# Two layers of cross-attention and feed-forward: tensors at multiples of 64 bytes, and layer 0's start and scores in another form

## The chip, the cores and the metric

The kernel runs on one core of one Trainium2 chip. The metric is the device time of one execution in microseconds (us). TensorE (PE) multiplies, its weight loads are shown as PEld; VectorE (DVE), ScalarE (ACT) and GpSimd (POOL) do the rest; SyncE (SP) issues most transfers.

## What is computed

`x` is (2, 2048, 512) in float32, the context (2, 154, 512). Four stages add to `x` in turn: cross-attention with 16 heads of 32 (layer 0), a feed-forward with gates and a top-8 choice of experts, cross-attention with 16 heads of 64 (layer 1), and a feed-forward whose hidden layer passes two butterfly transforms.

```python
def _L0_xattn_ref(queries, keys, values, w_q, b_q, w_k, b_k, w_v, b_v, w_o, b_o):
    q = _split_heads(queries @ w_q.T + b_q)
    k = _split_heads(keys @ w_k.T + b_k)
    v = _split_heads(values @ w_v.T + b_v)
    scores = jnp.einsum('bhqd,bhkd->bhqk', q, k) / jnp.sqrt(jnp.asarray(D_K, q.dtype))
    weights = jax.nn.softmax(scores, axis=-1)
    attn = jnp.einsum('bhqk,bhkd->bhqd', weights, v)
    ...
x = x + _L0_xattn_ref(_layernorm(x, axis=-1), ctx_1024, ctx_1024, ...)
x = x + _L0_ffn_ref(_layernorm(x, axis=-1), ...)
x = x + _L1_xattn_ref(_layernorm(x, axis=-1), ctx_1024, ...)
x = x + _L1_ffn_ref(_layernorm(x, axis=-1), ...)
```

## The kernel before

The 4096 rows are worked in 8 blocks of 512 (4 tiles of 128). Four programs follow each other: `attention(layer 0)`, `ffn0`, `attention(layer 1)`, `ffn1`. A product that wants precision is split in a high and a low part and done as three matmuls (`split_product`, L173 to L178; its matmuls all read L177 in the profile). Such operands are tiles of type F32R with a leading 2: in `ffn0` the rows `xnT_s[0]` (the tile `both_xnT`) for even blocks and `xnT_s[1]` (`ff_xnT_s`) for odd ones, the weights `w1_s` and `w2_s`, the hidden values `hid_s`; in `ffn1` the rows `both_last_xnT`, the weights `both_wexp` (the first four pieces), `ff_wexp` and `ff_wcon`, the hidden values `both_room`; in `attention` the rows `xnT_s`, the weights `wq_s`, `wo_s`, `w2_s`, the outputs `oT_s`.

Tensors in SBUF are allocated one behind another, in stacks that are freed together; each begins at the next multiple of 32 bytes. Every tensor's bytes for one partition are those of its shape behind the first number.

`attention` divides a block into 16 units `u`: a group `g` of 4 heads by a tile `t` of rows. For each unit: `scores` (L884 to L897) into one of two sets of PSUM banks (`score[u % 2]`, two banks each), the maximum on VectorE (`top`, L1253), four exponentials on ScalarE (L1046), `turn` (transposes of the probabilities, L905, drained at L1051), `turn_tail` (the last 26 keys of each head, L915, drained at L1060), `weigh` (times the values, L927), `normalise` on VectorE (L1262, L1264). The engines each run the same list of units. TensorE's list for unit u is: scores(u+2), turn(u), weigh(u-1), the fill work, turn_tail(u). ScalarE's: drain of turn(u), exponentials(u+2), the drains of the fill work, drain of the tail. VectorE's: maximum(u+2), normalise(u-1), statistics of the next rows, the drains of the fill work. scores(u+2) waits until the exponentials of u are done (`exp_done`), weigh(u-1) until the tail of u-1 is copied.

Fill work (`FILLS`, `PHASE_OF`, `FIRST_FILLS`, `fills(b, k)`) is what else the block needs, at fixed units k of block b: `xt` transposes the next rows, `q` makes queries, `ot` transposes outputs, `out` multiplies them with wo, and in blocks 2, 5, 6 and 7 of layer 0 the pieces of the butterfly matrices. All fill products go through two banks, `acc0` and `acc1`, in turn.

Layer 0 has dk = 32, so four heads fill the 128 partitions of a key bank. In `kz` the keys stand twice (`PAIR = (2, 1)`): for the pair j of each 64 rows, once with the second head's rows zeroed and once with the first's, by `half_mask` and `half_bias`; each product of 64 rows with 308 columns then gives two heads.

The start of layer 0 runs through the list `first` (keys `k` L764, values `v` part 0 L777, the transposed rows `xt` L793, values part 1, three of four `q`), then scores(0) and scores(1), then `late`: values part 2 and the folded keys `fold` (L784), which the routing of the next stage needs. VectorE and ScalarE drain the keys first and take the rows' statistics then. GpSimd begins at once with `mixing_matrices`: four butterfly matrices (the first from 4 x 7 passes, 88 passes in all), each pass a load of 512 KB (`at_bw`, queue q0) and four operations (L188 to L192).

## Time and profile before

| what | us |
|---|---|
| median of 3 runs | 4464.97 |
| lowest and highest | 4462.58, 4466.27 |
| profiled execution | 4466.64 |
| its span from first to last instruction | 4464.9 |
| layer 0's attention, start to 733.1 | 733.1 |
| first feed-forward, to the first unit of layer 1 at 2842.6 | 2109.5 |
| layer 1's attention, to 3668.7 | 826.1 |
| last feed-forward | 796.2 |

The page sums busy times by engine and by group of instructions; a busy TensorE is not one at its peak, since matmuls overlap. So the length of a matmul in a stream is read from groups of the same count, or from stretches. [...]

### The profile page before, as it was taken

What the parts mean: (1) busy time and instruction counts of PE and PEld (TensorE: products, weight loads), DVE (VectorE), ACT (ScalarE), POOL (GpSimd) and SP (SyncE); (2) the same over time, 40 slices, a digit from 0 to 9 for tenths busy, and PEclk for the clock granted to TensorE, in tenths of its full rate; (3) what the DMA queues carried; (4) which work ended last, traced back from release to release, by engine and by line L of the source; (5) the groups of instructions that cost most, each with busy time, mean ns of one, the idle gap of its engine ahead of it and who ended that gap; (6) DMA issues with size and microseconds to landing.
All of it is one profiled execution on the core that took longest, in us unless ns stands there. A gap on an engine that the chain in (4) does not pass through costs nothing. (4 is left out here: it accounts for less than half of the span.)

```text
span 4464.9 us, 59524 instructions
## 1 busy us (share of the span) xinstructions
PE 4282.5 (96%) x21688; PEld 3455.8 (77%) x21688; DVE 2212.9 (50%) x5593; ACT 1536.6 (34%) x3176; POOL 446.5 (10%) x495
## 2 busy tenths in 40 slices
PE   6999998999999999999999999899999998999999
PEld 4767766778888888888888887677777777888887
DVE  3434464787666666666666662334434442222222
ACT  3565554242221212121221211444444442222322
POOL 8888600000000000000000000000000000000000
PEclk7999999999999999999999999899999999999999
DMA  7675735766464646545464665200100015010000
GB/s 194 153 203 133 236 117 212 252 229 237 155 205 152 202 171 197 184 153 208 153 204 145 204 219 167 67 18 29 39 31 29 29 38 189 28 56 28 28 28 38
DMA packets 189068, 598.30 MB, mean 134 GB/s; under 512 B 27912, under 2 KB 40408, under 8 KB 161036
## 3 DMA queue, kind: packets, MB, share of 16 engines
q1 hardware_dynamic: 174860, 544.56, 35.6%
q0 software_dynamic: 13952, 50.34, 5.2%
q8 instruction: 160, 2.62, 0.2%
q14 instruction: 96, 0.79, 0.1%
HBM read 486.76 MB, written 107.10 MB: 133 GB/s over the span
## 5 line engine op out<-in xcount | busy, mean ns | idle before, releaser
L177 PE MATMUL ff_acc<-ff_w_s,ff_hid_s 128*128 128x512 f32 x3072 | 755.8, 395 | 0.0
L177 PEld LDWEIGHTS ff_acc<-ff_w_s,ff_hid_s 128*128 128x128 f32 x3072 | 569.7, 189 | 118.6
L177 PE MATMUL ff_work<-both_xnT,ff_w_s 128*128 128x512 f32 x2304 | 562.8, 397 | 12.3 <-DVE ff_w_s L1797 12.3
L177 PE MATMUL ff_work<-ff_xnT_s,ff_w_s 128*128 128x512 f32 x2304 | 543.4, 389 | 0.5 <-issue 0.5
L177 PEld LDWEIGHTS ff_work<-both_xnT,ff_w_s 128*128 128x128 f32 x2304 | 434.8, 189 | 117.6 <-DVE ff_w_s L1797 12.7
L177 PEld LDWEIGHTS ff_work<-ff_xnT_s,ff_w_s 128*128 128x128 f32 x2304 | 432.4, 188 | 90.9 <-issue 1.3
L1807 DVE TENSOR_TENSOR ff_hid_s<-ff_hid,ff_hid_s 128x512 fp32r<-128x512 f32 x256 | 177.0, 691 | 610.6 <-ACT ff_hid_s L1719 610.3
L177 PE MATMUL ff_acc<-ff_wcon,both_room 128*128 128x512 f32 x1536 | 378.3, 395 | 0.0
L927 PE MATMUL at_mixed<-at_v,at_ptS 128*128 128x66 f32 (+5 forms) x2560 | 329.7, 277 | 21.9 <-ACT at_ptS L1060 21.9
L1742 ACT ACTIVATE ff_silu<-ff_work,ff_bg 128x512 f32<-128x512 f32 x128 | 88.2, 689 | 748.9 <-PE ff_work L177 748.8
L927 PEld LDWEIGHTS at_mixed<-at_v,at_ptS 128*128 128x128 f32 (+1 forms) x2560 | 323.1, 200 | 27.3 <-ACT at_ptS L1060 27.3
L2106 DVE TENSOR_TENSOR both_room<-both_act,both_room 128x512 fp32r<-128x512 f32 x128 | 88.7, 693 | 511.3 <-ACT both_room L2069 511.0
L177 PEld LDWEIGHTS ff_acc<-ff_wcon,both_room 128*128 128x128 f32 x1536 | 287.4, 188 | 69.3
L1255 DVE TENSOR_REDUCE at_mx<-at_score 128x4 f32<-128x616 f32 x256 | 202.9, 793 | 270.7 <-PE at_score L895 269.3
L1046 ACT ACTIVATE at_probs<-at_score,at_mx 128x154 f32<-128x154 f32 x1024 | 315.5, 396 | 45.4 <-DVE at_mx L1255 41.8
L177 PE MATMUL ff_work<-both_last_xnT,ff_wexp 128*128 128x512 f32 x1152 | 284.5, 396 | 0.0
L177 PEld LDWEIGHTS ff_work<-both_last_xnT,ff_wexp 128*128 128x128 f32 x1152 | 216.4, 188 | 52.5
L1742 ACT ACTIVATE ff_silu<-ff_work 128x512 f32<-128x512 f32 x128 | 76.6, 598 | 516.8 <-PE ff_work L177 516.8
L2064 ACT ACTIVATE both_act<-ff_work,ff_bh 128x512 f32<-128x512 f32 x128 | 88.0, 688 | 462.2 <-PE ff_work L177 462.1
L1051 ACT COPY at_ptS<-at_pt 128x512 f32<-128x512 f32 x256 | 150.3, 587 | 186.4 <-PE at_pt L905 185.9
L895 PE MATMUL at_score<-at_kz,at_qT 64*128 64x154 f32 (+1 forms) x1536 | 210.4, 380 | 0.0
L177 PE MATMUL at_acc<-at_xnT_s,both_wq_s 128*128 128x512 f32 x768 | 191.6, 400 | 12.1 <-DVE both_oT_s L1206 12.1
(261 smaller groups left out, 5899.9 us busy)
## 6 DMA issues: line engine op xcount, KB each, us to landing
ff_w_s<-scratch_w1s SPq DMA_DIRECT2D x112, 1024.0 KB, 4.8
ff_w_s<-scratch_w2s SPq DMA_DIRECT2D x224, 512.0 KB, 3.6
ff_w_s<-scratch_w1s SPq DMA_DIRECT2D x112, 512.0 KB, 4.1
at_bw<-in_up_w POOLq DMA_DIRECT2D x44, 512.0 KB, 5.7
at_bw<-in_down_w POOLq DMA_DIRECT2D x44, 512.0 KB, 6.2
scratch_w1s<-ff_w_s SPq DMA_DIRECT2D x16, 1024.0 KB, 4.9
scratch_w2s<-ff_w_s SPq DMA_DIRECT2D x32, 512.0 KB, 5.1
both_xin<-scratch_x SPq DMA_DIRECT2D x9, 1024.0 KB, 4.9
```

The lines of the kernel that those rows point to most:

```text
L177: last = pe.matmul(out, lhsT(x), rhs(y), start=start and k == 0, stop=stop and k == 2)
L895: last = pe.matmul(score[u % 2][:, r, spot * CTX:(spot + PAIR[layer]) * CTX], qT[rows, f, t * P:(t + 1) * P], kz[rows, f, :, :], start=Tru ...
L927: last = pe.matmul(sums[:, j * VW:(j + heads) * VW], ptS[u % 2][0:n, k, :], v[0:n, FIRST_OF[k]:FIRST_OF[k] + heads, g, :], start=k == 1, s ...
L1046: act.activation(probs[u % 3][:, j, :], score[u % 2][:, r, spot * CTX:(spot + 1) * CTX], ACT.Exp, bias=mx[:, u % 2, 2 * r + spot:2 * r + s ...
L1051: act.copy(ptS[u % 2][:, 0:GH, :], pt[:, :].rearrange("p (j k) -> p j k", j=GH)).then_inc(z["pt_copied"], 1)
L1255: dve.tensor_reduce(mx[:, u % 2, :].rearrange("p (r q) -> p r q", r=2), sc, AX.X, ALU.max, negate=True).then_inc(z["top_ready"], 1)
L1742: act.activation(silu[u % 2][:, :], work[at["first", u] % 4][:, :], ACT.Silu, bias=bias).then_inc(z["silu_done"], 1)
L1807: dve.tensor_tensor(hid_s[u % 4][:, 1, :], hid[u % 2][:, :], hid_s[u % 4][:, 0, :].bitcast(F32), ALU.subtract).then_inc(z["hid_ready"], 1)
L2064: act.activation(act_out[i % 2][:, :], work.buf(i)[:, :], ACT.Gelu, bias=bh[:, i:i + 1]).then_inc(work.free(i), 1)
L2106: dve.tensor_tensor(h[:, 1, :], act_out[i % 2][:, :], h[:, 0, :].bitcast(F32), ALU.subtract).then_inc(z["hid_ready"], 1)
```

## The change

`place` allocates a tensor and, where its bytes for a partition leave 1 to 32 over when divided by 64, an unused one of 32 bytes behind it, so that the next begins at a multiple of 64. The small tiles of `choice_room` in the first feed-forward are left as they were, `share` uses the memory of `best2`, and the masks of the keys are gone. After it all the F32R tiles of `split_product` begin at multiples of 64.

```diff
+def place(stack, nc, name, shape, dt=F32):
+
+    t = stack.enter_context(nc.sbuf_tensor(name, shape, dt))
+    if 0 < 4 * math.prod(shape[1:]) % 64 <= 32:
+        stack.enter_context(nc.sbuf_tensor(name + "_rest", [P, 8], F32))
+    return t
...
-        sb = lambda name, shape, dt=F32: ctx.enter_context(nc.sbuf_tensor(f"{pre}_{name}", shape, dt))
+        sb = lambda name, shape, dt=F32: place(ctx, nc, f"{pre}_{name}", shape, dt)
...
-PAIR = (2, 1)
+ROWS = (4, 2)
...
-        kz = sb("kz", [P, FT, PAIR[layer], CTX])
+        kz = sb("kz", [P, FT, CTX])
...
-        score = [ps(f"score{i}", [P, 2, 512]) for i in range(2)]
-        head_at = lambda j: (j // 2, j % 2) if layer == 0 else (j % 2, j // 2)
+        R, SETS = ROWS[layer], 4 // ROWS[layer]
+        score = [ps(f"score{i}", [P, R, 512]) for i in range(SETS)]
+        head_at = lambda j: (j % R, j // R)
...
-                    if u >= 2:
-                        pe.wait_ge(z["exp_done"], (u - 1) * GH)
+                    if u >= SETS:
+                        pe.wait_ge(z["exp_done"], (u - SETS + 1) * GH)
                     for f in range(g * CG, (g + 1) * CG):
-                        for r in range(2):
-                            rows, spot = slice(64 * r, 64 * (r + 1)), f % CG
-                            last = pe.matmul(score[u % 2][:, r, spot * CTX:(spot + PAIR[layer]) * CTX],
-                                             qT[rows, f, t * P:(t + 1) * P], kz[rows, f, :, :], start=True, stop=True)
+                        for r in range(R):
+                            rows, spot = slice(dk * r, dk * (r + 1)), f % CG
+                            last = pe.matmul(score[u % SETS][:, r, spot * CTX:(spot + 1) * CTX],
+                                             qT[rows, f, t * P:(t + 1) * P], kz[rows, f, :], start=True, stop=True)
...
-                        if u + 2 < ALL:
+                        if u + 2 < ALL and layer:
                             scores(u + 2)
                         if u < ALL:
                             turn(u)
+                        if u + 2 < ALL and not layer:
+                            scores(u + 2)
```

The layer 0 keys are drained once per bank, with `bk` added, where masks made two. Layer 1 keeps its form of scores. At the start of layer 0:

```diff
-    late = values(2) + ([] if layer else [("fold", 0, c) for c in range(DC)])
+    late = values(2) if layer else []
...
+LATER_FOLD = (2, 4, 6, 8)
+    def later(b, k):
+
+        if layer or b:
+            return []
+        return [("v", 0, v_at(2, 0))] if k == 1 else [("fold", 0, LATER_FOLD.index(k))] if k in LATER_FOLD else []
...
 (SyncE)
+                    sp.dma_start(xin[:, :, :], rows_of(x_in[0])).then_inc(z["x_loaded"], 16)
                     for c in range(DC):
                         sp.dma_start(ctx_k[:, c, :, :], a["ctxT"][:, c * P:(c + 1) * P, :].rearrange("b p s -> p b s")).then_inc(z["ctx_loaded"], 16)
...
 (ScalarE)
+                    deviations_of(0)
+                    rows_normalised(0, range(TILES))
                     for what in first[:FT]:
                         drain(*what)
-                    deviations_of(0)
-                    rows_normalised(0, range(TILES))
...
 (VectorE)
+                    rows_statistics(0, range(TILES))
+                    rows_shift(0)
                     for what in first[:FT]:
                         drain(*what)
-                    rows_statistics(0, range(TILES))
-                    rows_shift(0)
...
 (GpSimd)
+                    pool.wait_ge(z["wv_loaded0"], 16)
+                    pool.wait_ge(z["raw1"], 16)
                     mixing_matrices(pool, a, s, z, ident, by, bw, bt)
```

SyncE's list keeps its order otherwise: behind the values' part 2 (`v_done`, 3) stand the stores of the values and the loads of wo, which ScalarE splits in units 2 and 3 of block 0.

TensorE's rows from the first scores (L895) on, before; L777 is a value product, L784 a fold, L905 turn, L177 here a query product, L915 the tail, L927 weigh:

```order
L895 MATMUL at_score<-at_kz,at_qT 128x308 x4
L777 MATMUL at_acc<-at_wv,both_ctx_k 128x512 x4
L784 MATMUL at_acc<-both_keyz,at_wqT 128x128 x16
L895 MATMUL at_score<-at_kz,at_qT 128x308 x2
L905 MATMUL at_pt<-at_ident,at_probs 128x128 x4
L177 MATMUL at_acc<-at_xnT_s,at_wq_s 128x512 x12
L915 MATMUL at_mixed<-at_ident,at_probs 104x128
L895 MATMUL at_score<-at_kz,at_qT 128x308 x2
L905 MATMUL at_pt<-at_ident,at_probs 128x128 x4
L927 MATMUL at_mixed<-at_v,at_ptS 128x66 x2
```

The same place in the changed kernel, where L917 is scores, L927 turn, L188 the query product, L937 the tail, L949 weigh, L799 the value product:

```order
L917 MATMUL at_score<-at_kz,at_qT 128x154 x8
L927 MATMUL at_pt<-at_ident,at_probs 128x128 x4
L917 MATMUL at_score<-at_kz,at_qT 128x154 x4
L188 MATMUL at_acc<-at_xnT_s,at_wq_s 128x512 x12
L937 MATMUL at_mixed<-at_ident,at_probs 104x128
L927 MATMUL at_pt<-at_ident,at_probs 128x128 x4
L917 MATMUL at_score<-at_kz,at_qT 128x154 x4
L949 MATMUL at_mixed<-at_v,at_ptS 128x66 x2
L949 MATMUL at_mixed<-at_v,at_ptS 128x33
L949 MATMUL at_mixed<-at_v,at_ptS 128x66
L949 MATMUL at_mixed<-at_v,at_ptS 128x33
L799 MATMUL at_acc<-at_wv,both_ctx_k 128x512 x4
```

Scores now stand behind turn, four matmuls for two, and the value product behind the first weigh.

VectorE's rows at the start of layer 0, before (L1182 drains keys, L1143 takes statistics, L1154 makes the shift, L1160 splits wq):

```order
L1182 TENSOR_SCALAR both_kz_next<-at_acc,at_half_mask,at_half_bias 128x154 x8
L1143 BN_STATS at_stats<-at_xin 128x6 x4
L1147 BN_AGGR at_mv<-at_stats 128x2 x4
L1152 RECIPROCAL at_rstd<-at_std 128x4
L1154 SCALAR_TENSOR_TENSOR at_shift<-at_mv,at_rstd 128x4
L1194 TENSOR_TENSOR both_vm<-at_acc,both_bv 128x16x32
L1160 TENSOR_TENSOR at_wq_s<-both_wq,at_wq_s 128x1024 x2
```

And in the changed kernel (L1157 statistics, L1168 shift, L1196 keys, L1174 wq):

```order
L1157 BN_STATS at_stats<-at_xin 128x6 x4
L1161 BN_AGGR at_mv<-at_stats 128x2 x4
L1166 RECIPROCAL at_rstd<-at_std 128x4
L1168 SCALAR_TENSOR_TENSOR at_shift<-at_mv,at_rstd 128x4
L1196 TENSOR_SCALAR both_kz_next<-at_acc,at_bk 128x154 x4
L1208 TENSOR_TENSOR both_vm<-at_acc,both_bv 128x16x32
L1174 TENSOR_TENSOR at_wq_s<-both_wq,at_wq_s 128x1024 x2
```

The statistics moved ahead of the keys, whose drains are four where there were eight.

## Rows read from the trace of the kernel before

**Rows 1.** The page: busy times, and two groups (busy, mean ns, idle before).

```profile
PE 4282.5 (96%) x21688; PEld 3455.8 (77%) x21688; DVE 2212.9 (50%) x5593; ACT 1536.6 (34%) x3176; POOL 446.5 (10%) x495
...
L177 PE MATMUL ff_work<-both_xnT,ff_w_s 128*128 128x512 f32 x2304 | 562.8, 397 | 12.3 <-DVE ff_w_s L1797 12.3
...
L177 PE MATMUL ff_work<-ff_xnT_s,ff_w_s 128*128 128x512 f32 x2304 | 543.4, 389 | 0.5 <-issue 0.5
```

**Rows 2.** Stretches: length; PE, PEld, DVE, ACT, POOL busy; clock, DMA share, GB/s.

```profile
0.00:59.52 59.52, 32.30 (x100) 20.14 (x100) 17.02 (x30) 14.80 (x24) 45.00 (x58) 0.89 0.74 209
59.52:149.15 89.63, 79.76 (x424) 59.45 (x424) 38.93 (x75) 51.81 (x131) 76.54 (x80) 0.79 0.63 153
149.15:224.33 75.18, 71.18 (x437) 54.90 (x438) 32.55 (x70) 43.20 (x115) 62.85 (x69) 0.95 0.63 167
```

**Rows 3.** Instructions by tile: count, ns min/median/max, first and last start.

```profile
L177 PE MATMUL ff_work<-both_last_xnT,ff_wexp x1152: 392/396/397, 3745.6 to 4447.4; 128*128 128x512 f32 x192
...
L177 PE MATMUL ff_work<-both_last_xnT,both_wexp x384: 387/389/763, 3726.4 to 4380.3; 128*128 128x512 f32 x192
...
L177 PE MATMUL ff_acc<-ff_wcon,both_room x1536: 391/396/484, 3737.2 to 4457.6; 128*128 128x512 f32 x192
...
L177 PE MATMUL at_acc<-at_xnT_s,both_wq_s x768: 389/396/497, 2816.6 to 3590.7; 128*128 128x512 f32 x192
...
L177 PE MATMUL at_acc<-at_w_s,at_xnT_s x384: 390/393/505, 2980.5 to 3714.0; 128*128 128x512 f32 x192
```

**Rows 4.** Stretches of two blocks of the first feed-forward, columns as in rows 2.

```profile
1280.16:1533.67 253.51, 251.44 (x1157) 205.49 (x1155) 163.71 (x479) 56.84 (x89) 0.00 (x0) 1.00 0.53 180
1533.67:1782.31 248.64, 246.71 (x1156) 205.66 (x1157) 162.36 (x477) 55.75 (x88) 0.00 (x0) 1.00 0.55 181
```

**Rows 5.** Time line, unit 9 of block 1 in layer 0: start, us, what, idle before.

```profile
194.17 0.79 PE L895 MATMUL at_score<-at_kz,at_qT 64*128 64x308 f32 x4
...
194.89 0.66 PE L905 MATMUL at_pt<-at_ident,at_probs 128*128 128x128 f32 x4
...
195.01 0.80 DVE L1255 TENSOR_REDUCE at_mx<-at_score 128x4 f32<-128x616 f32 x1
...
196.06 1.24 ACT L1046 ACTIVATE at_probs<-at_score,at_mx 128x154 f32<-128x154 f32 x4
...
197.16 0.61 ACT L1012 CAST at_xnT_s<-at_acc 128x512 fp32r<-128x512 f32 x1
...
197.63 0.63 ACT L1019 CAST at_oT_s<-at_acc 128x512 fp32r<-128x512 f32 x1
...
198.11 0.32 ACT L1060 COPY at_ptS<-at_mixed 104x128 f32<-104x128 f32 x1
```

**Rows 6.** Time line, a block of scores in layer 1.

```profile
3305.21 0.80 PE L895 MATMUL at_score<-at_kz,at_qT 64*128 64x154 f32 x8
...
3305.94 0.33 PE L905 MATMUL at_pt<-at_ident,at_probs 128*128 128x128 f32 x1
```

**Rows 7.** Time line, a unit of layer 0 without other work.

```profile
209.46 0.32 PE L915 MATMUL at_mixed<-at_ident,at_probs 128*104 128x128 f32 x1 [0.60 <-DVE at_o L1264]
```

**Rows 8.** Time line of the start.

```profile
15.69 7.30 PE L764 MATMUL at_acc<-both_ctx_k,at_wk 128*128 128x308 f32 x16 [15.69 <-DMA at_wk<-in_wkT]
...
29.41 2.46 DVE L1143 BATCH_NORM_STATS2 at_stats<-at_xin 128x6 f32<-128x512 f32 x4
...
36.20 1.94 PE L793 MATMUL at_acc<-at_ident,at_xin 128*128 128x128 f32 x8 [4.96 <-issue]
...
37.30 5.61 DVE L1160 TENSOR_TENSOR at_wq_s<-both_wq,at_wq_s 128x1024 fp32r<-128x1024 f32 x2 [3.56 <-ACT at_wq_s L974]
...
43.66 1.94 PE L793 MATMUL at_acc<-at_ident,at_xin 128*128 128x128 f32 x8 [5.52 <-DVE at_xnT_s L1202]
```

**Rows 9.** DMA queue q0 up to 60 us: packets, MB, share of 16 engines.

```profile
q0 software_dynamic: 1527, 5.53, 38.3%
```

**Rows 10.** A stretch of block 0, columns as in rows 2.

```profile
79.62:117.17 37.55, 32.45 (x133) 24.42 (x130) 13.89 (x30) 20.57 (x48) 32.07 (x33) 0.50 0.53 122
```

More of the change, by code:

```diff
@@ L14 @@
 from contextlib import ExitStack
+import math
 F32 = mybir.dt.float32
@@ L2136, in sb @@
     def sb(stack, name, shape, dt=F32):
-        return stack.enter_context(nc.sbuf_tensor(f"both_{name}", shape, dt))
+        return place(stack, nc, f"both_{name}", shape, dt)
     with ExitStack() as third:
```

87 lines of the change are left out of this document (40 added, 47 removed).

## The prediction, made before the changed kernel ran

> **What bounds the kernel now.** I read the page first, then the stages with busy time by engine, then the time line where a stage is not full. On the page TensorE is busy for 4282.5 of 4464.9 us [rows 1], so a change must either shorten its own work or fill its holes. The stage view says where holes are [rows 2]: until the first scores at 59.52 us TensorE works 32.30 us; block 0 of layer 0 (59.52 to 149.15, with a granted clock of 0.79) is busy 79.76 of 89.63 us; block 1 is 71.18 of 75.18. Behind that, in the two blocks of the first feed-forward that [rows 4] shows, TensorE is busy 251.44 of 253.51 us and 246.71 of 248.64 us: there every nanosecond of a matmul counts, and no other engine comes near.
>
> **Addresses.** [...] By the declared sizes, in the kernel before, `ff0`'s weights `w1_s`, `w2_s`, its `hid_s` and `xnT_s1`, `ff1`'s `wexp` and `wcon`, layer 1's `wo_s`, `xnT_s`, `w2_s`, and layer 0's `oT_s` leave 32 over when divided by 64; the tiles with the prefix `both_` and layer 0's `xnT_s`, `wq_s`, `wo_s` leave 0. The page has an experiment ready made: `ff0` takes its rows from `both_xnT` (0) in even blocks and `ff_xnT_s` (32) in odd ones, against the same weights (32). 2304 matmuls each, 562.8 against 543.4 us [rows 1]: 8.4 ns apiece. In [rows 4] the block with unlike remainders is 253.51 us, the next one 248.64. The same in `ff1`: against the rows in `both_last_xnT` (0), weights in `both_wexp` (0) give a median of 389 ns, weights in `ff_wexp` (32) 396 ns; `ff_wcon` (32) with `both_room` (0) 396 ns [rows 3]. So what costs is a moving and a stationary operand with unlike remainders, about 7 ns of a 128x512 matmul, and the change makes all alike. Pairs that become alike: `both_xnT`/`w_s` 2304 matmuls, `ff_wcon`/`room` 1536, `last_xnT`/`ff_wexp` 1152, `both_wq_s` 768, all at 396 where 389 is to be had [rows 1, 3]: 5760 x 7 ns = 40.3 us. `both_oT_s`/`at_wo_s`, 768, and layer 0's output product, 384, have no row here; at 6 ns, a little less than the others, they are 6.9 us. The first block of the first feed-forward also starts up and splits its weights on VectorE, so I take 1 off. **Term 1: -46 us.**
> Two readings stand against it. The output product of layer 1, `at_w_s`/`at_xnT_s`, has 32 in both and still reads 393 [rows 3]. And by the sizes the fast pairs lie apart by exact multiples of 8192 bytes, this slow one by 128 over a multiple of 512, while the pairs that the change mends come to lie 64 or 192 over one. The bounds are therefore 0 and -46. I take -46, because the pairs that share their remainder are the fast ones in the large groups; the other end is the first rival.
>
> **The score product of layer 0.** Before, a unit (128 rows, four heads) takes two products on 64 rows each with 308 key columns, half of them zeros; now four on 32 rows with 154. The block of scores takes 0.72 us (from 194.17 to 194.89, [rows 5]). [...] Layer 1 has pairs on 64 rows with 154 columns, four passes: 0.73 us for the x8 that start at 3305.21, up to the transposes at 3305.94 [rows 6], and 4 x 0.128 + 0.2 agrees. Four strips side by side make it 2 x 0.128 + 0.2 = 0.46: 0.26 us less a unit. No row shows four strips side by side; the ends are all four at once (0.46) and two at a time, which is layer 1's 0.73, no gain. I take 0.47, nearer to the first, since two strips already start within the same pass.
> [...]
> In units without other work (the one from 207.16 to 210.42, 3.26 us) TensorE waits 0.60 us for the normalised output [rows 7], but scores stand in that same ring (scores, weighing, normalising, tail, next transposes), so they too gain 0.25.
>
> **The single set of score banks.** [...] scores(u+2) now waits until exp(u+1) is done, and they are issued after the transposes of u, not before: the maximum on VectorE, which ran under the transposes, now starts later. Chain from the start of scores, durations from [rows 5]: 0.6 until they are seen, 0.80 maximum, 1.24 exponentials: 2.7 us, and the next scores come 3.0 us later in the lightest unit. It fits. On ScalarE the tail copy (0.32) is queued behind the exponentials and the casts of the fill work, and the weighing on TensorE waits for it. With one cast (0.5 us of its own, as from 197.16 to 197.63) the chain is 3.3 to 3.4 us from scores to weighing, TensorE's way 3.5. With two (transposed rows and outputs, units 9 and 10 of a block) it is 3.85 against 3.6: these two lose what they had to gain and some 0.4 us more. The sum for a block: 14 x 0.25 - 0.4 = 3.1 us; seven blocks, of which two have units bound by first_rows or loads: **term 2: -20 us** (0 to -30).
>
> **The start.** Now: keys from 15.69, the values; the statistics of the rows only at 29.41, behind the key drains on VectorE, so the rows are normalised at 36 and TensorE turns them at 36.20, having waited 5.0 us; then the two subtractions that split wq, from 37.30, take 5.61 us, and TensorE waits until 43.66 for the next turn, 5.5 us; scores at 59.52 [rows 8]. After: rows come first by DMA, the statistics run while keys are multiplied, both waits for them go (-5). GpSimd's butterflies, and their loads on q0, which took 38.3% of the DMA engines' time up to 60 us [rows 9], start only when wq has landed. The rows add 1 MB ahead of wk, the absent 512 KB loads take as much away, so keys start at 12 to 16 us; the split of wq costs between 1.1 us (its 1024 columns at the rate of other subtractions, 0.69 us for 512, is 1.3) and 2.8 us each, as GpSimd has begun or not: -3. One key activation and one copy per bank where there were two: -1. Less of the stretch at half clock and earlier loads: -4. **Term 3: -13 us** (-6 to -18).
> **Block 0.** The third value product (3.7 us) and the folded keys (4.7) go from ahead of it into units 1 and 2, 4, 6, 8. They still run on TensorE; in unit 4, where it waits for the next rows, a fold is free: -1. The scores gain 14 x 0.25 = -3.5. Against that: scores(1) now waits for exp(0), and scores(2) for exp(1): +2. And SyncE holds wo's loads behind the third value product, so they leave some 15 us later against ScalarE's use of wo in unit 2: a wait of about 4 us: +4. The granted clock was 0.50 from 79.62 to 117.17, where TensorE did 32.45 us of work in 37.55 [rows 10]; I let half of that stretch's loss (some 8 of 16 us) return, as folds now fill those units: -5 with a wide margin. **Term 4: -4 us** (-14 to +8).
> The later start of GpSimd (about 18 us) moves its matrices. It is busy for 446.5 us in all, at 76.54 us in each 89.63 [rows 1, 2], so until some 530 us; the first matrix is 28 of its 88 passes, done near 175 and now near 193 us, while block 2, which needs it in its fourth unit, begins at 224 - 13 - 4 - 3: no wait, or a small one. Smaller key stores and loads are hidden.
>
> **Sum.** -46 - 20 - 13 - 4 = -83 on the span of 4464.9: 4382. The profiled execution took 4466.64, 1.7 more than both its span and the median of 4464.97; that median stands for the whole, so the forecast is 4382.
>
> **Rivals.** *Remainders are not what matters.* The fast pairs lie at whole multiples of a larger step, 64 or 192 bytes beside it is as bad as 32, and [rows 3]'s `at_w_s` shows that a shared remainder is not enough. Then term 1 is 0: 4465 - 37 = 4428 (4408 to 4445), and the change's first item does nothing. [...]
> *Two strips at a time.* The score block stays at 0.72 us; with one set of banks term 2 becomes about +3: 4405, with the first rival 4451.
> *Slower.* TensorE's clock. Scores wait for the exponentials of the unit before, light units leave TensorE idle more often, and the granted clock falls to half as it did from 79.62 to 117.17 [rows 10]. A block has 71.18 us of TensorE work [rows 2]; at half clock it costs up to 65 more. It decides the case when more than one whole block, or a sixth of all units, runs so: two blocks give 4382 + 130 = 4512. Against it: in block 1 units of 3.26 us with 0.6 of waiting kept a clock of 0.95.
>
> **Chances.** The sum as it stands, 4382 (own range 4362 to 4404): 0.45. Remainders don't matter, 4428: 0.33. Two strips at a time: 0.10. Slower by the clock or the single set: 0.06. The start gives nothing, otherwise as forecast or as the first rival: 0.06. The range 4362 to 4440 leaves out the last cases' ends. A measurement of this kernel can tell some 0.2% (9 us) from no change: faster 0.90, within 0.04, slower 0.06.
>
> **What would show it.** Term 1: blocks of the first feed-forward all near 248.6 us and medians of 389 for `both_xnT`, `ff_wexp`, `ff_wcon`; were they 396, the first rival holds. Term 2: 0.46 us between the start of scores and the next product, light units of 3.0, units 9 and 10 at 3.4 to 3.8. Term 3: first scores near 46 us, no wait of TensorE for rows. Term 4: block 1 begins near 132 us, a wait for wo on ScalarE in unit 2. A clock below 0.9 in blocks 1 to 7 would make the prediction wrong.

## The result, and the profile after

The changed kernel takes 4428.73 us (median of 5 runs, 4420.91 to 4440.09), the kernel before in the same session 4464.97 (4462.15 to 4471.82): a ratio of 0.9923, 95% interval 0.9911 to 0.9935, or 29 to 40 us. The forecast was 4382; the time lies inside the range and on the number of the first rival, 4428. The profiled execution was a long one, 4440.09, with a span of 4438.3 us, 26.6 less than before. All parts below are made against that span.

The page, and the stretches that answer to [rows 1] and [rows 2] (same columns):

```profile
PE 4248.5 (96%) x22200; PEld 3469.2 (78%) x22200; DVE 2208.9 (50%) x5587; ACT 1532.6 (35%) x3171; POOL 444.9 (10%) x495
...
L188 PE MATMUL ff_work<-both_xnT,ff_w_s 128*128 128x512 f32 x2304 | 554.4, 394 | 12.2 <-DVE ff_w_s L1814 12.2
L188 PE MATMUL ff_work<-ff_xnT_s,ff_w_s 128*128 128x512 f32 x2304 | 543.4, 389 | 1.0 <-issue 1.0
```

```profile
0.00:48.12 48.12, 30.95 (x101) 19.19 (x101) 14.99 (x24) 11.88 (x19) 23.19 (x34) 0.89 0.71 208
48.12:130.08 81.96, 67.44 (x495) 54.72 (x494) 39.59 (x74) 50.91 (x130) 69.64 (x75) 0.85 0.60 158
130.08:201.43 71.35, 67.80 (x502) 55.87 (x500) 30.74 (x70) 43.10 (x116) 60.08 (x65) 0.95 0.60 163
```

The start, block 0 and block 1 are 11.4, 7.7 and 3.8 us shorter: 22.9 of the 26.6 that the span lost. TensorE's own work is 34 us less while the span is 26.6 less, so some of the gain came back as waiting. And `both_xnT` against `w_s` is at 394 ns, not at the 389 of the other rows. The two blocks that answer to [rows 4], and three tiles that answer to [rows 3]:

```profile
1260.13:1511.48 251.35, 249.17 (x1158) 205.38 (x1156) 163.76 (x479) 56.87 (x89) 0.00 (x0) 1.00 0.54 181
1511.48:1762.02 250.54, 248.27 (x1157) 206.86 (x1157) 162.66 (x477) 55.74 (x88) 0.00 (x0) 0.99 0.55 180
```

```profile
L188 PE MATMUL ff_work<-both_last_xnT,ff_wexp x1152: 391/394/398, 3721.2 to 4420.1; 128*128 128x512 f32 x192
...
L188 PE MATMUL ff_acc<-ff_wcon,both_room x1536: 387/394/482, 3712.9 to 4430.1; 128*128 128x512 f32 x192
...
L188 PE MATMUL at_acc<-at_w_s,at_xnT_s x384: 388/392/501, 2959.0 to 3689.6; 128*128 128x512 f32 x192
```

The block on `both_xnT` went from 253.51 to 251.35, not to 248.6, and the one on `ff_xnT_s`, whose operands had kept their distance, from 248.64 to 250.54. The second difference does not come from the length of the matmuls: those of `ff_xnT_s` start 226.7 ns apart in both kernels. It is TensorE's clock. In this block the granted clock is 0.50 for 3.41 us. Its matmuls of `hid_s` with `w2_s` start 427 ns apart (median), those of the whole group 229.7, so the stretch costs 1.6 us (an estimate). TensorE had been busy 5.40 of the 7.00 us before it fell. In the block of the kernel before the clock is 1.00. The stretch, columns as in [rows 2]:

```profile
1547.07:1550.48 3.41, 3.41 (x11) 2.75 (x10) 3.38 (x8) 0.00 (x0) 0.00 (x0) 0.50 0.49 207
```

The start (answers to [rows 8]) is shorter, but of the two waits that the prediction saw going only the first is gone: TensorE turns the first rows at 24.41 us, right behind the value product. The second is still 5.31 us (5.52 before), because the split of wq again took over 5 us on VectorE and the operation that TensorE waits for stands behind it (L1216):

```profile
10.78 10.36 PE L786 MATMUL at_acc<-both_ctx_k,at_wk 128*128 128x308 f32 x32 [10.78 <-DMA at_wk<-in_wkT]
...
24.41 0.60 PE L815 MATMUL at_acc<-at_ident,at_xin 128*128 128x128 f32 x4
...
31.38 1.94 PE L815 MATMUL at_acc<-at_ident,at_xin 128*128 128x128 f32 x8 [5.31 <-DVE at_xnT_s L1216]
33.97 5.79 PE L799 MATMUL at_acc<-at_wv,both_ctx_r 128*52 128x512 f32 x8 [0.64 <-DVE at_xnT_s L1216]
39.69 8.50 PE L188 MATMUL at_acc<-at_xnT_s,at_wq_s 128*128 128x512 f32 x36
```

```profile
5.82 2.47 DVE L1157 BATCH_NORM_STATS2 at_stats<-at_xin 128x6 f32<-128x512 f32 x4 [3.80 <-DMA at_xin<-in_x]
...
25.22 5.41 DVE L1174 TENSOR_TENSOR at_wq_s<-both_wq,at_wq_s 128x1024 fp32r<-128x1024 f32 x2
```

Unit 9 of block 1 (answers to [rows 5]): the four strips of scores start at 172.97 and the next product at 173.45, 0.48 us where 0.72 was. Behind them stands VectorE's maximum, and one unit later TensorE waits 0.16 us for the tail's copy, as the prediction had it for units 9 and 10:

```profile
172.45 0.60 PE L927 MATMUL at_pt<-at_ident,at_probs 128*128 128x128 f32 x4
...
172.97 0.54 PE L917 MATMUL at_score<-at_kz,at_qT 32*128 32x154 f32 x8
...
173.45 1.30 PE L949 MATMUL at_mixed<-at_v,at_ptS 128*128 128x66 f32 x10
...
173.59 0.80 DVE L1269 TENSOR_REDUCE at_mx<-at_score 128x4 f32<-128x616 f32 x1 [0.29 <-PE at_score L917]
...
176.83 1.30 PE L949 MATMUL at_mixed<-at_v,at_ptS 128*128 128x66 f32 x10 [0.16 <-ACT at_ptS L1083]
```

From the starts of `turn` one can read how long each unit of layer 0 is. A light unit went from 3.26 to 3.06, one with queries from 5.28 to 5.08, one with outputs from 5.57 to 5.36. The blocks by these starts (the eighth is 15 units), in us; TensorE's time line of each kernel is the source of this table and of unit 13 below:

| kernel | first turn | b0 | b1 | b2 | b3 | b4 | b5 | b6 | b7 | last turn |
|---|---|---|---|---|---|---|---|---|---|---|
| before | 69.7 | 79.3 | 75.2 | 94.5 | 76.4 | 82.0 | 89.4 | 99.2 | 67.3 | 733.1 |
| after | 52.1 | 77.5 | 71.4 | 95.6 | 75.0 | 76.2 | 94.7 | 100.6 | 70.1 | 713.3 |

17.6 us are gained by the first turn and 1.8 in block 0, but blocks 1 to 7 together gain 0.5, where term 2 had 20. Two places stand out. In unit 13 of block 5 (14.11 us, before 6.34) TensorE waits for a piece of `mid_up`, and in unit 4 of block 3 (12.45 us, before 11.82) a shift of 128x4 on VectorE takes 2.80 us:

```profile
529.67 2.07 PE L887 MATMUL at_acc<-at_fmix,at_fwide 128*128 128x128 f32 x8 [5.33 <-DMA at_fwide<-scratch_mid_up]
```

```profile
313.08 2.80 DVE L1168 SCALAR_TENSOR_TENSOR at_shift<-at_mv,at_rstd 128x4 f32<-128x4 f32 x1
...
313.36 1.28 POOL L199 TENSOR_TENSOR at_bt<-at_by,at_bw 128x512 f32<-128x512 f32 x1
...
314.58 1.28 POOL L200 TENSOR_TENSOR at_bt<-at_by,at_bw 128x512 f32<-128x512 f32 x1
...
315.92 0.81 ACT L990 ACTIVATE at_xin<-at_xin,at_shift,at_rstd 128x512 f32<-128x512 f32 x1 [2.04 <-DVE at_shift L1168]
```

The shift ends at 315.88, GpSimd's second operation at 315.86.

### The profile page after: what moved, and what is told of

It reads as the page before. It is cut to its first block and busy times, and to the rows that moved or that the text cites. A ratio compares the mean times of both kernels' runs of the same rounds, so it can differ in the third digit from the quotient of the medians.

```text
span 4438.3 us, 60541 instructions
## 1 busy us (share of the span) xinstructions
PE 4248.5 (96%) x22200; PEld 3469.2 (78%) x22200; DVE 2208.9 (50%) x5587; ACT 1532.6 (35%) x3171; POOL 444.9 (10%) x495
## 5 line engine op out<-in xcount | busy, mean ns | idle before, releaser
L188 PE MATMUL ff_acc<-ff_w_s,ff_hid_s 128*128 128x512 f32 x3072 | 760.2, 397 | 0.0
L188 PEld LDWEIGHTS ff_acc<-ff_w_s,ff_hid_s 128*128 128x128 f32 x3072 | 572.0, 190 | 120.1
L188 PE MATMUL ff_work<-both_xnT,ff_w_s 128*128 128x512 f32 x2304 | 554.4, 394 | 12.2 <-DVE ff_w_s L1814 12.2
L188 PE MATMUL ff_work<-ff_xnT_s,ff_w_s 128*128 128x512 f32 x2304 | 543.4, 389 | 1.0 <-issue 1.0
L188 PEld LDWEIGHTS ff_work<-both_xnT,ff_w_s 128*128 128x128 f32 x2304 | 435.1, 189 | 110.2 <-DVE ff_w_s L1814 12.6
L188 PEld LDWEIGHTS ff_work<-ff_xnT_s,ff_w_s 128*128 128x128 f32 x2304 | 432.4, 188 | 91.5 <-issue 1.8
L188 PE MATMUL ff_acc<-ff_wcon,both_room 128*128 128x512 f32 x1536 | 375.5, 395 | 0.0
L949 PE MATMUL at_mixed<-at_v,at_ptS 128*128 128x66 f32 (+5 forms) x2560 | 339.2, 281 | 25.3 <-ACT at_ptS L1083 25.0
L949 PEld LDWEIGHTS at_mixed<-at_v,at_ptS 128*128 128x128 f32 (+1 forms) x2560 | 320.1, 198 | 50.6 <-ACT at_ptS L1083 42.3
L188 PEld LDWEIGHTS ff_acc<-ff_wcon,both_room 128*128 128x128 f32 x1536 | 288.3, 188 | 66.3
L188 PE MATMUL ff_work<-both_last_xnT,ff_wexp 128*128 128x512 f32 x1152 | 284.3, 395 | 0.0
L188 PEld LDWEIGHTS ff_work<-both_last_xnT,ff_wexp 128*128 128x128 f32 x1152 | 216.1, 188 | 52.0
L188 PE MATMUL at_acc<-at_xnT_s,both_wq_s 128*128 128x512 f32 x768 | 190.9, 400 | 12.1 <-DVE both_oT_s L1220 12.1
L188 PE MATMUL at_acc<-both_oT_s,at_wo_s 128*128 128x512 f32 x768 | 187.7, 400 | 1.4 <-DVE both_oT_s L1220 1.4
```

Source lines behind the costliest of these rows:

```text
L188: last = pe.matmul(out, lhsT(x), rhs(y), start=start and k == 0, stop=stop and k == 2)
L949: last = pe.matmul(sums[:, j * VW:(j + heads) * VW], ptS[u % 2][0:n, k, :], v[0:n, FIRST_OF[k]:FIRST_OF[k] + heads, g, :], start=k == 1, s ...
```

## The experiments

Ratios are against the kernel before on the same chip, with their 95% intervals; the gain in us is the ratio times that session's median of before (4463.56 for e1 to e4, 4462.91 for e5 to e8, 4462.62 for e9 to e12).

| kernel | median | ratio (interval) | gain |
|---|---|---|---|
| changed kernel | 4428.73 | 0.9923 (0.9911 to 0.9935) | 34 |
| e1 pads only | 4457.28 | 0.9982 (0.9971 to 0.9992) | 8 |
| e2 no pads | 4448.13 | 0.9965 (0.9951 to 0.9978) | 16 |
| e3 scores only | 4449.04 | 0.9963 (0.9949 to 0.9977) | 17 |
| e4 equal 512 | 4397.56 | 0.9850 (0.9836 to 0.9864) | 67 |
| e5 e4, GpSimd at once | 4411.23 | 0.9881 (0.9858 to 0.9903) | 53 |
| e6 e4, 256 apart | 4401.12 | 0.9870 (0.9849 to 0.9891) | 58 |
| e7 e4, late work back | 4405.74 | 0.9872 (0.9848 to 0.9895) | 57 |
| e8 e5, wo early, last pairs | 4400.81 | 0.9863 (0.9841 to 0.9885) | 61 |
| e9 e4, shift by columns | 4394.33 | 0.9843 (0.9829 to 0.9857) | 70 |
| e10 e9, wo early, last pairs | 4384.70 | 0.9822 (0.9809 to 0.9836) | 79 |
| e11 e10, one wait of GpSimd | 4392.66 | 0.9846 (0.9829 to 0.9862) | 69 |
| e12 start only | 4454.26 | 0.9978 (0.9969 to 0.9987) | 10 |

### Which part brings what: e1, e2, e3, e12

**e1**, the kernel before with `place` in it and nothing else:

```diff
-        sb = lambda name, shape, dt=F32: ctx.enter_context(nc.sbuf_tensor(f"{pre}_{name}", shape, dt))
+        sb = lambda name, shape, dt=F32: place(ctx, nc, f"{pre}_{name}", shape, dt)
```

> The kernel before with the addresses of the changed kernel and nothing else: every tensor at a multiple of 64 bytes, scores and start as before. Theory A (the forecast's term 1: a shared remainder by 64 is what counts): 46 us faster, 4419, blocks of the first feed-forward all near 248.6. Theory B (only starts that lie a whole multiple of a larger step apart, 512 bytes or more, give the short matmul; 64 or 192 bytes beside it do not): what the changed kernel's own trace showed of the matmuls, 229.9 ns for 234.0 with both_xnT and about as much for the output and query products, at most 16 us, less 1.9 us for each block on ff_xnT_s: 8 to 16 us faster, 4449 to 4457, blocks 251.4 and 250.5 in turn.

Measured: 8 us, at the lower edge of theory B. The large groups read as in the changed kernel, 554.7 us for `both_xnT` (562.8 before) and 543.4 for `ff_xnT_s`:

```profile
L186 PE MATMUL ff_work<-both_xnT,ff_w_s 128*128 128x512 f32 x2304 | 554.7, 394 | 12.1 <-DVE ff_w_s L1809 12.1
```

By the starts of the matmuls some 16 us are saved in the groups that the padding moved. The 8 us that are missing agree with the clock: the mean granted clock was 0.9778 over the eleven executions of e1 and 0.9796 over the sixteen of the kernel before, and 0.0018 of 4455 us is 8 us (an estimate). The blocks on `ff_xnT_s` show it too: 248.47 us at a clock of 1.00, 250.20 and 250.24 at 0.99. Why the clock was lower, no run shows.

**e2**, the changed kernel without the padding:

```diff
-    if 0 < 4 * math.prod(shape[1:]) % 64 <= 32:
-        stack.enter_context(nc.sbuf_tensor(name + "_rest", [P, 8], F32))
```

> The changed kernel without the 32 bytes of padding: the operands of split_product lie as in the kernel before, scores and start are the new ones. Theory A: 46 us slower than the changed kernel, 4475. Theory B: 8 to 16 slower, 4437 to 4445, with blocks of the first feed-forward at 253.5 and 248.6 in turn. Terms 2 to 4 of the forecast are measured by it: it should lie 37 us under the kernel before by the forecast, about 20 by the profile of the changed kernel (which was of one of its longer executions).

Measured: 4448.13, 16 us under before. That is a little beyond what theory B gave, and far from the 4475 of theory A.

**e3**, e2 with the old start:

```diff
-    late = values(2) if layer else []
+    late = values(2) + ([] if layer else [("fold", 0, c) for c in range(DC)])
...
-                    pool.wait_ge(z["wv_loaded0"], 16)
-                    pool.wait_ge(z["raw1"], 16)
```

(and rows behind the context, statistics behind the key drains, as before)

> The kernel before with the new score products alone (four strips of 32 rows, one set of banks, scores behind the transposes, keys drained once): the start, GpSimd's start and the addresses are those of before. By the forecast's term 2 20 us faster (4445). By the profile of the changed kernel a unit gains 0.20 in place of 0.25 us, and the blocks with pieces of the matrices gain nothing: 10 to 14 us faster, if that loss comes from the scores; if it comes from GpSimd's later start, this kernel has no such loss and is 17 to 22 us faster.

Measured: 17 us. By its time line blocks 1 to 7 take 568.6 us against 584.1 before: the seven blocks do gain 15.5 when nothing else is changed, and unit 13 of block 5 is 6.14 us. The changed kernel has 15.0 us more in these blocks. Of them 8.0 are in unit 13 of block 5, 3.0 in unit 4 of block 3 (9.42 us in e3), and 3.3 in the last two units of block 7, where the granted clock was 0.75 over the last 11.8 us and 1.00 in e3.

**e12**, the kernel before with the new start alone:

```diff
+                    pool.wait_ge(z["wv_loaded0"], 16)
+                    pool.wait_ge(z["raw1"], 16)
...
-    late = values(2) + ([] if layer else [("fold", 0, c) for c in range(DC)])
+    late = values(2) if layer else []
```

> The kernel before with the new start alone: rows first, statistics ahead of the key drains, GpSimd's waits, third value product and folded keys in block 0; old scores, old addresses. Forecast (terms 3 and 4 without the scores): 13 faster at the start, block 0 about as before (-1, +4, -5): 15 us faster, 4448. Rival from e2 and e3 (4448.1 and 4449.0, so with the new scores the start gave 1 us): what it gains before block 1 (9 us by their traces) is lost in block 5, where TensorE waits for at_fwide of the later matrices: 0 to 4 us faster, 4459 to 4463.

Measured: 10 us (6 to 14), between the two. First turn at 52.8, block 0 76.0, so 20.2 us are gained by the end of block 0; blocks 1 to 7 then take 589.2 against 584.1, with 11.20 us in unit 13 of block 5. So a quarter of the start's gain is given back, 4.9 us of it in that unit. Scores and start alone add up to 27 us, but together (e2) they are 16. Pads alone and e2 add up to 24 (about 8 to either side by their intervals), the changed kernel has 34 (5 to either side).

A part of both differences is the clock. The span times the mean granted clock is an estimate of the time with the clock at 1.00 throughout. It counts waits for DMA as if they shrank too, and the clocks are on record to 0.001, which is 4 us. The medians over all executions (for the kernel before of the changed kernel's own session no clocks are on record, so that of e1 to e3 stands for it):

| kernel | span times clock | below before |
|---|---|---|
| before (session of e1 to e3) | 4372 | |
| e1 pads only | 4356 | 16 |
| e2 no pads | 4351 | 21 |
| changed kernel | 4335 | 37 |
| e3 scores only | 4357 | 15 |
| before (session of e12) | 4374 | |
| e12 start only | 4369 | 4 |

So measured, pads and e2 add up to the changed kernel (16 and 21 to 37), and scores and start nearly to e2 (15 and 4 to 21). Of the 10 us of the new start alone some 6 came with a higher clock (over block 0 of its trace 0.90 for 0.76). The traces show when the clock was lower, not why it fell there.

### What an address costs: e4, e6

**e4**: small tensors move behind the operands. In `ffn0`, and likewise in `attention` and `ffn1`:

```diff
-        ident = sb("ident", [P, P])
-        eps = sb("eps", [P, 1])
         fold_s = shared["fold"]
-        bg, bu, bd = sb("bg", [P, FI]), sb("bu", [P, FI]), sb("bd", [P, D])
...
+        ident = sb("ident", [P, P])
+        eps = sb("eps", [P, 1])
+        bg, bu, bd = sb("bg", [P, FI]), sb("bu", [P, FI]), sb("bd", [P, D])
         shares = sb("shares", [P, SLOTS, P])
```

> The changed kernel with its small tensors (identity, eps, three biases) allocated behind the operands of split_product and not ahead of them, so that rows and weights start an exact multiple of 512 bytes apart: both_xnT and w1_s, room and wcon, both_oT_s and wo_s (of 8192 not), and of 8192 as well last_xnT and ff_wexp, layer 1's xnT_s and wq_s. Nothing else changes. Theory A: no gain, since all were at multiples of 64 already. Theory B with 512 as the step: blocks of the first feed-forward 248.6 in place of 251.4 and 250.5 (8 x 2.3 = 19 us), the last feed-forward 233.4 to 227 ns for 1152 matmuls and 231.5 to 227 for 1536 (14 us), layer 1 some 3: about 33 us faster than the changed kernel, 4396. With 8192 as the step: only ff_wexp and wq_s gain, about 9 us, 4420.

Measured: 4397.56, the 4396 of theory B with 512. A block on each of the two rows tiles, and the tiles of the last feed-forward:

```profile
1252.47:1501.05 248.58, 246.09 (x1158) 205.36 (x1156) 163.82 (x479) 56.88 (x89) 0.00 (x0) 1.00 0.56 184
1999.93:2248.34 248.41, 246.04 (x1157) 205.64 (x1158) 162.35 (x476) 55.76 (x88) 0.00 (x0) 1.00 0.55 181
```

```profile
L188 PE MATMUL ff_work<-both_last_xnT,ff_wexp x1152: 389/389/389, 3694.3 to 4378.3; 128*128 128x512 f32 x192
...
L188 PE MATMUL ff_acc<-ff_wcon,both_room x1536: 387/389/476, 3686.1 to 4388.3; 128*128 128x512 f32 x192
```

This is what term 1 had promised for these groups: 389 ns, and 248.2 to 248.9 us a block where the granted clock was 1.00 (two blocks with 3.4 us at 0.50 in them took 249.6 and 250.0). 2048 bytes over a multiple of 8192 between `both_xnT` and `w1_s` do no harm. e2 has the same scores and the same start with the addresses of the kernel before, and e4 is 51 us under it (9 to either side by the intervals), where term 1 had 46.

**e6**: e4 with 256 bytes between rows and weights.

```diff
+        gap = sb("gap", [P, 64])
         wexp = sb("wexp", [P, FI - WEXP_FIRST, 2, DC, P], F32R)
```

> The kernel of e4_equal_512 with 256 bytes of other tensors between the rows and the weights: w1_s against both rows tiles, ff_wexp against last_xnT, wcon against room, wo_s against both_oT_s, layer 1's xnT_s against wq_s and layer 0's against its wq_s all start a multiple of 512 and 256 bytes apart (2304, 256, 2304, 2304, 7936, 7936); hid_s and w2_s stay equal. If 512 is the step: those 9000 matmuls go from 226.7 to between 229 and 234 ns (what differences of 32 to 192 showed), 25 to 60 us slower than e4, 4423 to 4458. If the step is 256 or less: no change, 4398.

Measured: 4401.12, with an interval that overlaps that of e4. The matmuls stay short:

```profile
L188 PE MATMUL ff_work<-both_last_xnT,ff_wexp x1152: 388/389/390, 3692.2 to 4376.3; 128*128 128x512 f32 x192
...
L188 PE MATMUL ff_acc<-ff_wcon,both_room x1536: 387/389/481, 3684.1 to 4386.3; 128*128 128x512 f32 x192
```

So the step is not larger than 256.

The starts are those that the tensors get when the kernels are built; no trace has them. In the kernel before, `both_xnT` starts at byte 32896 of a partition, `ff_xnT_s` at 78624 and `w1_s` at 103200, so they are 70304 and 24576 bytes apart, 160 and 0 over; `eps` of the first feed-forward, 4 bytes, is at 68224 and the next tensor, `bg`, at 68256. In e4 `both_xnT` is at 32896 and `w1_s` at 100480, 67584 apart and 0 over.

The mean time between the starts of neighbouring matmuls of one group (those under 260 ns), by what the distance of the two operands' starts, whichever lies higher, leaves over a multiple of 256 bytes; the last column is the same pair in a kernel in which it is at 0 over:

| bytes over | pair, kernel | ns | at 0 over |
|---|---|---|---|
| 0 | `ff_xnT_s`/`w_s`, all kernels | 226.7 | |
| 0 (256 over 512) | `both_xnT`/`w_s`, `wcon`/`room`, e6 | 226.8 | |
| 32 | `ff_wexp` and `wcon`, before | 233.3 | 226.7 and 226.8 (e4) |
| 64 | `ff_wexp`, after; `wcon`, after | 233.4; 231.5 | 226.7; 226.8 (e4) |
| 64 | layer 1's `w2_s`/`xnT_s`; `both_wq_s`/`xnT_s`, after | 229.2; 229.4 | 228.3 (e8); 229.2 (e4) |
| 128 | layer 1's `w2_s`/`xnT_s`, before | 232.6 | 228.3 (e8) |
| 160 | `both_xnT`/`w_s`, before | 234.0 | 226.7 (e4) |
| 192 | `both_xnT`/`w_s`, after | 229.9 | 226.7 (e4) |

None of these pairs is longer at 0 over than at another distance. Since 128 over costs 4.3 ns, half the step is not enough. How much a distance costs is not given by this number alone: 64 over costs 0.2 and 0.9 ns in two pairs and 4.7 and 6.7 in two others. With 0 over, the start modulo 64 plays no part: `ff_xnT_s` and `w_s` are at 226.7 in the kernel before, where both leave 32. Two groups whose own operands are at 0 over in every kernel became shorter as well, `w2_s`/`hid_s` from 229.1 to 227.3 and `both_last_xnT`/`both_wexp` from 228.3 to 226.7 in e4, so something beside the pair itself counts too; the runs do not show what.

### What layer 0 loses again: e5, e7, e9

**e5**: e4 with GpSimd started at once.

```diff
-                    pool.wait_ge(z["wv_loaded0"], 16)
-                    pool.wait_ge(z["raw1"], 16)
```

> The kernel of e4_equal_512 with GpSimd's two waits (for wv and for wq) taken out, so that its butterflies and their loads begin at once, as in the kernel before; nothing else changes. Forecast (term 3: the later start spares the split of wq 3 us and the first loads some 2, and costs nothing later): about 5 us slower than e4, 4403. Rival (the matrices come late where they are used): unit 13 of block 5 took 14.11, 12.69 and 13.69 us in the three kernels in which GpSimd starts later, and 6.33, 6.33 and 6.14 in those in which it starts at once, with TensorE waiting for at_fwide; without the waits this is 6.1 again: 7 to 8 us faster in block 5, less what the start loses, 4390 to 4395.

Measured: 4411.23, 14 us slower than e4 (the two intervals just overlap), so the forecast's sign, at more than twice its size. Both mechanisms are there, and by the last turn of layer 0 they leave e5 7.9 us behind. The rest of the 14.6 us between the two profiled spans comes later, 6.2 of it in the first feed-forward, whose program is the same in both; 4.0 of these are in its first block, at a granted clock of 0.96 for 0.97. This rest is not explained. The first: wk lands at 20.19 us in place of 10.89, the first scores come at 56.23 in place of 44.39.

```profile
20.19 10.97 PE L786 MATMUL at_acc<-both_ctx_k,at_wk 128*128 128x308 f32 x32 [20.19 <-DMA at_wk<-in_wkT]
...
56.23 0.54 PE L917 MATMUL at_score<-at_kz,at_qT 32*128 32x154 f32 x8
```

The second: unit 13 of block 5 is 6.13 us again and block 5 90.1 for 102.0. But it is not that the matrices come late. The DMA view of the 17 us from 515 on in the changed kernel, and then of the 11 from 526 on in e5 (queue: packets, MB, share; issues: count, KB, us to landing):

```profile
q0 software_dynamic: 438, 1.60, 34.2%
...
at_fwide<-scratch_mid_up SPq DMA_DIRECT2D x2, 256.0 KB, 16.5
```

```profile
q0 software_dynamic: 18, 0.06, 1.3%
...
at_fwide<-scratch_mid_up SPq DMA_DIRECT2D x3, 256.0 KB, 6.4
```

In the changed kernel GpSimd's loads for its last matrix still run beside the pieces of block 5, and a piece takes 16.5 us to land instead of 6.4. TensorE then waits 5.33 us, and the granted clock is 0.50 for 6.8 us from 526.5 on, so that the eight matmuls behind the wait take 2.07 us, where eight of the kind take 1.05 in e5. Over all kernels, the end of GpSimd's work on `at_bw` against unit 13:

| kernel | GpSimd ends | unit 13 begins | it takes |
|---|---|---|---|
| before | 530.0 | 549.9 | 6.34 |
| e3 | 528.0 | 535.8 | 6.14 |
| e5 | 530.0 | 535.8 | 6.13 |
| e8 | 531.5 | 522.8 | 9.27 |
| e12 | 546.5 | 530.0 | 11.20 |
| after | 544.0 | 517.9 | 14.11 |
| e6 | 544.7 | 512.8 | 15.81 |

No kernel that begins unit 13 behind GpSimd's end is slow there (e1 neither, 6.33 us), and all that begin it ahead are (e2, e4, e7, e9, e10 and e11 too, 11.1 to 14.0).

**e7**: e4 with the late work back ahead of unit 0.

```diff
-    late = values(2) if layer else []
+    late = values(2) + ([] if layer else [("fold", 0, c) for c in range(DC)])
```

> The kernel of e4_equal_512 with the third value product and the folded keys back in front of unit 0, as in the kernel before; rows first and GpSimd's waits stay. Forecast (terms 3 and 4): the move costs block 0 a wait for wo (4 us in the forecast) and gives a fold for nothing (1 us), so this is some 3 us faster than e4. Rival (the next rows end block 0 anyway: unit 4 of each block waits for DMA and normalising, 5 to 12 us where 5.3 would do): first transposes 8 us later, block 0 shorter by as much, the same time within 3 us.

Measured: 4405.74, 8 us slower than e4 by the medians, with intervals (0.9848 to 0.9895, 0.9836 to 0.9864) that touch. First turn 61.8 for 48.7, block 0 72.1 for 77.9: by the end of block 0 it is 7.3 us behind, so by these traces to have the work in block 0 is a gain, against both expectations.

**e9**: e4 with another form of the shift.

```diff
-                    dve.scalar_tensor_tensor(out=shift[:, :], in0=mv[:, :, 0], scalar=-1.0, in1=rstd[:, :],
-                                             op0=ALU.mult, op1=ALU.mult).then_inc(z["shift_ready"], 1)
+                    for t in range(TILES):
+                        dve.tensor_scalar(shift[:, t:t + 1], mv[:, t, 0:1], rstd[:, t:t + 1], -1.0,
+                                          ALU.mult, ALU.mult).then_inc(z["shift_ready"], 1)
```

> The kernel of e4_equal_512 with the shift of the next rows (128x4, minus mean times 1/deviation) made by four operations that take one tensor and a column each, in place of one with two tensors. In the traces the old one takes 0.16 us or up to 3.25, and where it is long it ends within 0.03 us of the end of a GpSimd operation (0.95 and 2.81 us in blocks 3 and 5 of e4); ScalarE, and TensorE in unit 4, wait for it. Theory (it is held up by GpSimd's operations, and this sets how long unit 4 of a block takes and why executions differ): each of the four stays near 0.06 to 0.17 us, unit 4 of block 5 falls from 11.89 to 7.2 us, that of block 3 from 9.01 to 8.3: some 5 us faster than e4, 4393, and the spread between executions of the other e-kernels (10 us) doesn't return. Rival (the rows or the transfers end unit 4): no change in units 4, 4398.

Measured: 4394.33, 3 us by the medians, within the interval of e4. The operation itself is never held up in the new form, at 0.20 us where the theory had 0.06 to 0.17 (count: ns min/median/max), the old form first, in e4:

```profile
L1168 DVE SCALAR_TENSOR_TENSOR at_shift<-at_mv,at_rstd x17: 161/161/2815, 10.8 to 3565.0; 128x4 f32<-128x4 f32 x17
```

```profile
L1169 DVE TENSOR_SCALAR at_shift<-at_mv,at_rstd x68: 202/204/215, 10.6 to 3561.1; 128x1 f32<-128x1 f32 x68
L1264 DVE SCALAR_TENSOR_TENSOR at_shift<-at_mv,at_rstd x1: 1977/1977/1977, 251.0 to 251.0; 128x4 f32<-128x4 f32 x1
```

The one left in the old form (L1264) still took 1.98 us. In eleven traces with the old form 56 of 99 shifts up to 620 us took over 0.3 us, up to 3.25, and every one of them ended within 0.11 us of the end of a GpSimd instruction. Unit 4 of block 5 is 7.22 us (e4: 11.89), of block 3 8.69 (9.01). The second half of the theory falls: the spread between executions is still 11 us, and in e10 unit 4 of block 3 took 10.24 with the new form.

### The versions that gain most: e8, e10, e11

**e8** takes e5, **e10** takes e9 with GpSimd's waits; both load wo right behind the second rows and put the last two pairs at multiples of 512:

```diff
                 sp.dma_start(xin[:, :, :], rows_of(x_in[1])).then_inc(z["x_loaded"], 16)
+                if not layer:
+                    for k in range(2):
+                        sp.dma_start(raws[2 + k][0], pieces(a["wo0"])[:, 2 * k:2 * k + 2, :]).then_inc(z[f"raw{2 + k}"], 16)
                 sp.wait_ge(z["k_done"], FT)
...
+            sb("gap2", [P, 96])
             w2_s = sb("w2_s", [P, 2, DC, D], F32R)
...
+            sb("gap2", [P, 16])
             oT_s = sb("oT_s", [P, 2, FT, BLOCK], F32R)
```

> The kernel of e4_equal_512 with GpSimd at once, wo of layer 0 loaded right behind the second rows (not behind the third value product), and the last two pairs (layer 0's oT_s and wo_s, layer 1's w2_s and xnT_s, before 64 and 128 bytes over) at multiples of 512 too. If remainders by 512 matter everywhere: 384 x 3 ns and 384 x 6 ns, 3 us; ScalarE's wait for wo in units 2 and 3 of block 0 goes (unit 3 took 10.38 us, 5.4 without it): 5 us, as far as the wait for rows in unit 4 doesn't take it back; and what e5 gives. About 4385, bounds 4378 and 4398.

Measured: 4400.81, 10 us under e5 by the medians, with intervals that overlap; by the traces unit 3 of block 0 takes 6.05 for 10.76, and `at_w_s` falls from 393 to 389:

```profile
L188 PE MATMUL at_acc<-at_w_s,at_xnT_s x384: 387/389/504, 2944.2 to 3670.8; 128*128 128x512 f32 x192
```

The 4385 were not reached, since e5's part had the other sign.

> e9 with wo of layer 0 loaded behind the second rows and the last two pairs at multiples of 512, as in e8, but with GpSimd's waits kept. From e8 against e5 (10 us by the medians, of which unit 3 of block 0 5 us and the pairs 2 us by the traces): 7 us faster than e9, 4386, bounds 4380 and 4398.

Measured: 4384.70, 10 us under e9 by the medians (7 expected), with intervals that overlap, and the fastest: 79 us under before and 45 under the changed kernel.

**e11** is e10 without the second wait:

```diff
                     pool.wait_ge(z["wv_loaded0"], 16)
-                    pool.wait_ge(z["raw1"], 16)
```

> e10 with the first of GpSimd's two waits only (for wv, not for the second half of wq). GpSimd starts some 2 to 6 us earlier: the wait for at_fwide in unit 13 of block 5 (7 us over 6.1) gets shorter by that, 3 us faster than e10 if the start of the kernel doesn't suffer; e5 showed that with both waits gone the first scores come 12 us later. So 4383 to 4392.

Measured: 4392.66, 8 us slower than e10, with intervals that overlap. Unit 13 of block 5 was not shorter (14.00 for 11.08), though GpSimd ended at 541.9 for 544.7: unit 13 began 7 us earlier too. Its profiled execution has the shorter span of the two (4386.9, 4390.1), so the traces don't explain the medians; this stays open.

## Why the prediction was right and wrong

The forecast was 83 us less, the measured gain is 34 to 36. Most of what is missing is term 1; the rest is a wait that term 4 put at nothing, and time at the lower clock.

**Term 1, -46: this is the step that failed.** "So what costs is a moving and a stationary operand with unlike remainders ... and the change makes all alike" held two properties for one. The fast pairs of the kernel before shared their remainder by 64 and lay whole multiples of 8192 bytes apart; only the second matters, and a multiple of 256 is enough. The padding gave a common remainder and left 64, 128 or 192 bytes over between the operands. So `ff_wexp` stayed at 233.4 ns, `wcon` went from 233.3 to 231.5 and `both_xnT` from 234.0 to 229.9, where 226.7 was to be had; only layer 1's two pairs, at 229.2 and 229.4, came within 1 ns of their shortest. Measured: 8 us (e1, 4 to 13), which is 16 by the matmuls less some 8 by a lower clock. The reading that stood against term 1 in the prediction (`at_w_s` slow with like remainders, [rows 3]) was the decisive row, and e4 shows that the first rival's reason is the right one, though 192 over cost 3 ns and not 7. The price, 7 ns a matmul, and the size of the term were right for addresses that do it: e4 is 51 us under e2.

**Term 2, -20: right in mechanism, and nearly in size.** A block of scores takes 0.48 us and a light unit gains 0.20 in place of 0.25. Units 9 and 10 of block 1, 3.36 us before, last 3.16 and 3.38, where 3.4 to 3.8 was forecast, while unit 11 grew from 5.56 to 5.71. With scores alone (e3) blocks 1 to 7 gain 15.5. The 0.128 and 0.2 us in the prediction's sum stand in no row. In layer 1 of the kernel before, the four passes on each 64 rows start 0.235, 0.131 and 0.135 us apart (medians), and in the block of [rows 6] the next product starts 0.22 behind the last of them. In the changed kernel's unit 9 the four strips start within 0.02 us, their second pass 0.235 behind the first, and the next product 0.24 behind that, 0.48 in all. In the changed kernel the gain disappears: 8.0 of the 15.0 us by the wait that term 4 put at nothing, 3.0 by a shift on VectorE beside GpSimd, 3.3 at a low clock in block 7.

**Term 3, -13: measured -11.4** (first scores at 48.12, forecast 46), but not from the parts in the forecast. The keys start 4.9 us earlier (10.78; the forecast had 12 to 16), and from there to the first turned rows it is 6.9 us less, with the first wait of 5.0 gone. Of the second wait, which the forecast had gone too, 5.31 of 5.52 us remain, and the stretch behind it is no shorter. So the size is partly luck. The split of wq was not cheaper: 5.41 us, with operations of 1.22 and 4.28. In e4 both took 1.22, the wait was 2.24 and the first scores came at 44.39. These two subtractions read two tensors each in SBUF, like the shift. What GpSimd's later start is worth at the start was larger than the 2 to 4 us in the forecast: in e5, with GpSimd at once, the first scores come 12 us behind those of e4.

**Term 4, -4: measured -7.7 for block 0.** The wait for wo is there, about as forecast: TensorE waits 4.49 us in unit 3 (8.76 us), and with the load earlier (e10) the unit takes 5.67. Larger than forecast is what the clock gave back: 0.85 over 81.96 us for 0.79 over 89.63 is 6.5 us by estimate, where the prediction had 5. **"No wait, or a small one" for the later matrices was wrong.** The prediction asked when a matrix is complete, not what its loads are doing meanwhile: GpSimd works on its loads until 544 us, block 5 begins earlier by 29 us, and unit 13 meets them: 7.8 us in block 5 in the profiled execution, 4.9 by the same unit in e12. Everything that made the kernel faster up to block 5 brought unit 13 further into these loads.

**The rivals.** The first gave the time (4428) and its mechanism was right for term 1; its other terms, -37 in all, are 16 in e2, so that the time fits partly by chance: the padding was worth something, and the rest less than 37. Two strips at a time: excluded by 0.48 us. The slower case by the clock did not come in its form, a whole block at half clock: over blocks 1 to 5 it was 0.91 to 1.00. But the clock took a share that no term had. Over blocks 1 to 7 it was 0.96 before and 0.94 after, some 12 us by estimate (0.02 of 584 us). In block 6 it was below the 0.9 that the prediction named as a sign, at 0.88 (0.91 before), beside little work of GpSimd and waits for the pieces, and the block is 1.4 us longer:

```profile
543.00:643.00 100.00, 88.90 (x529) 64.99 (x528) 65.23 (x296) 51.07 (x134) 2.98 (x4) 0.88 0.38 122
```
